# Local attention of a four-layer gated cross-attention kernel: whole loads, 32-row tiles and a maximum pass that runs ahead

## The edit

The local run gets code of its own. All its keys and queries are loaded by eight DMAs into tiles that are free at that time, without the block-wise zeros, so each head uses 32 rows of TensorE by itself (three parts of 8, the extra row, zeros). Scores for maxima are made two heads and both query tiles at a time, 1024 columns to one DVE reduction; maxima of four units are turned and moved by one step ("rows") and four small DMAs. The maximum pass runs LEAD = 7 units ahead of the fills. In the seven last units, which have no maxima of their own to make, the 16 first pieces of the global run are placed. Heads of the local run are turned out at one time, through the exponential's banks, after nine pieces of the global run's unit 1.

The diff, cut to its core:

```diff
-        self.order = "" if self.local else HIDDEN if mask else PLAIN
-        self.turn, self.ahead, self.late = (2, 5, 0) if self.local else (3, 9, 1) if mask else (3, 9, 1)
...
-        self.fills = PAIRS * self.kt
+        self.fills = HG if self.local else PAIRS * self.kt
         self.c = QT * PAIRS * len(self.chunks)
-        self.uses = self.c + 1
+        self.uses = 0 if self.local else self.c + 1
...
 LOCAL = 1
+LEAD = 7
+GLOBAL_FROM = UNITS - LEAD
...
+def local_uses():
+
+    out = []
+    for n in range(UNITS):
+        out += [("scores", n, 0), ("scores", n, 1)]
+        if n % HG == 0 and n:
+            out.append(("rows", n // HG - 1, 0))
+    return out + [("rows", B - 1, 0)]
...
+        m16_loc = sb("m16_loc", [P, B, QT, HG, HG], F16)
...
+        half16 = lambda m: m.bitcast(F16)[:, 0:HG * S].rearrange("p (n q) -> p n q", q=S)
+        kl = [kp2[0][:, 0:HG * S].rearrange("p (n q) -> p n q", q=S), kp2[1][:, 0:HG * S].rearrange("p (n q) -> p n q", q=S),
+              half16(wfcT[:, :]), half16(wprT[:, :, :].rearrange("p c d -> p (c d)"))]
+        ql = ([half16(w_up[i][:, :]) for i in range(2)]
+              + [half16(w_dn[i][:, :, :].rearrange("p c d -> p (c d)")) for i in range(2)])
+        ms_loc = on[:, :, :].rearrange("p t d -> p (t d)").bitcast(F16)[0:HG * HG, 0:B * S].rearrange("p (b q) -> p b q", q=S)
...
+            def local_loads():
+
+                sp.wait_ge(zeroed, 16 * B)
+                for b in range(B):
+                    sp.dma_start(ql[b], q_d[1][HG * b:HG * b + HG].rearrange("n p q -> p n q")).then_inc(lin[b], 16)
+                    sp.dma_start(kl[b], k_d[LOCAL][HG * b:HG * b + HG].rearrange("n p q -> p n q")).then_inc(lin[b], 16)
+
+            def local_maxima():
+
+                for b in range(B):
+                    sp.wait_ge(lp_free, ROWS_AT[b] + 1)
+                    for i in range(HG):
+                        at = R * i + KQ
+                        sp.dma_start(ql[b][at:at + 1, :, :], ms_loc[HG * i:HG * i + HG, b, :]).then_inc(lms_in[b], 16)
...
             def loads_start(r):
                 pass1(r, 0, 0)
                 pass1(r, 1, 1)
-                if r.u0:
+                if r.layer == 1:
+                    local_maxima()
+                    sp.wait_ge(fill, RUNS[LOCAL].fill0 + HG * HG)
+                elif r.u0:
                     sp.wait_ge(fill, r.fill0)
                 pass2(r, 0, 0)
...
+            def local_attention(r):
+                def evac(n):
+                    act.wait_ge(pv, FREE_PT + r.step0 + (n + 1) * r.kt)
+                    act.activation(o_all[:, n, :], po[:, 0:S], ACT.Copy).then_inc(o_ok, 1)
+
+                for n in range(UNITS):
+                    if n >= 2:
+                        act.wait_ge(pv, FREE_PT + r.step0 + (n - 1) * r.kt)
+                    for i in range(HG):
+                        act.wait_ge(fill, r.fill0 + n * r.fills + i + 1)
+                        act.activation(el[n % 2][:, i, :], pe_[(n * r.fills + i) % 3][:, :], ACT.Exp).then_inc(exped, 1)
+                    if n:
+                        evac(n - 1)
+                evac(UNITS - 1)
...
+            def local_maxima():
+
+                for w, (kind, n, z) in enumerate(USES):
+                    dve.wait_ge(lp, w + 1)
+                    if kind == "scores":
+                        dve.tensor_reduce(m16_loc[:, n // HG, :, 2 * z:2 * z + 2, n % HG].rearrange("p q e -> p e q"),
+                                          pa[w % 2][:, :, :].rearrange("p e (q n) -> p e q n", q=QT),
+                                          AX.X, ALU.max, negate=True).then_inc(lp_free, 1)
+                    else:
+                        dve.tensor_copy(ms_loc[:, n, :], pa[w % 2][:, 0, :].bitcast(F16)[0:HG * HG, 0:S]
+                                        ).then_inc(lp_free, 1)
...
+                        if after_first and r.layer == 1 and at == r.ahead:
+                            heads_out(RUNS[LOCAL])
...
-                bank = lambda T: PB[T % 4].rearrange("p (h c) -> p h c", c=R)
+                bank = lambda T: PB[4 * r.local + T % 4].rearrange("p (h c) -> p h c", c=R)
...
+                def local_scores(w):
+
+                    kind, n, z = USES[w]
+                    b, g = n // HG, n % HG
+                    if w >= 2:
+                        pe.wait_ge(lp_free, w - 1)
+                    if kind == "rows":
+                        pe.wait_ge(lp_free, SCORED[n])
+                        for qt in range(QT):
+                            ins = pe.transpose(pa[w % 2][:, 0, :].bitcast(F16)[0:HG * HG, qt * P:qt * P + P],
+                                               m16_loc[:, n, qt, :, :].rearrange("p i n -> p (i n)"), ident16[:, :])
+                        ins.then_inc(lp, 1)
                         return
+                    if g == 0 and z == 0:
+                        pe.wait_ge(lin[b], 32)
+                    for e in range(PAIRS):
+                        rows_ = slice(R * (PAIRS * z + e), R * (PAIRS * z + e) + R)
+                        for qt in range(QT):
+                            ins = pe.matmul(pa[w % 2][:, e, qt * S:qt * S + S], ql[b][rows_, g, qt * P:qt * P + P],
+                                            kl[b][rows_, g, :], start=True, stop=True)
+                    ins.then_inc(lp, 1)
+
+                def local_fill(l, n, i):
+
+                    b, g, f = n // HG, n % HG, HG * n + i
+                    pe.wait_ge(exped, FREE_EXP + l.fill0 + f - 2)
+                    if g == 0 and i == 0:
+                        pe.wait_ge(lms_in[b], 16 * HG)
+                    rows_ = slice(R * i, R * i + R)
+                    for t in range(LKT):
+                        ins = pe.matmul(pe_[f % 3][:, t * S:t * S + S], kl[b][rows_, g, t * P:t * P + P], ql[b][rows_, g, :],
+                                        start=True, stop=True)
+                    ins.then_inc(fill, 1)
+
+                def local_product(l, n):
+
+                    pe.wait_ge(vg_ok, l.u0 + n + 1)
+                    pe.wait_ge(o_ok, l.u0 + n + 1)
+                    pe.wait_ge(exped, FREE_EXP + l.fill0 + HG * (n + 1))
+                    for t in range(LKT):
+                        for j in range(HG):
+                            ins = pe.matmul(po[R * j:R * j + R, 0:S], vg[n % 2][:, t, j, :],
+                                            el[n % 2][:, j, t * S:t * S + S], start=(t == 0), stop=(t == LKT - 1))
+                        ins.then_inc(pv, 1)
+
+                def local_attention(l):
+
+                    done, early = BEFORE[LEAD], r.pieces(first=True)
+                    for w in range(done):
+                        local_scores(w)
+                    for n in range(UNITS):
+                        last = BEFORE[n + 1 + LEAD] if n < GLOBAL_FROM else len(USES)
+                        local_fill(l, n, 0)
+                        local_fill(l, n, 1)
+                        local_fill(l, n, 2)
+                        if n:
+                            local_product(l, n - 1)
+                        if done < last:
+                            local_scores(done)
+                        local_fill(l, n, 3)
+                        for w in range(done + 1, last):
+                            local_scores(w)
+                        done = last
+                        at = [max(0, (m - GLOBAL_FROM) * len(early) // (UNITS - GLOBAL_FROM)) for m in (n, n + 1)]
+                        if at[1] and not at[0]:
+                            pe.wait_ge(lp_free, len(USES))
+                        for k, j in early[at[0]:at[1]]:
+                            piece(0, 0, k, first=True)
+                    local_product(l, UNITS - 1)
+
+                if r.layer == 1:
+                    local_attention(RUNS[LOCAL])
+                else:
+                    for k, j in r.pieces(first=True):
+                        piece(0, 0, k, first=True)
+                        if r.mask and j < KT:
+                            mask_turn(j)
                 for k in range(r.ahead):
                     piece(1, 1, k)
+                if r.layer == 1:
+                    heads_out(RUNS[LOCAL], range(0, NT))
+                    pe.wait_ge(o_n, NT * LOCAL + NT)
...
+                if tiles[0] == 0 and not r.local:
                     pe.wait_ge(score_free, FREE_SCORE + r.use0 + UNITS * r.uses)
+                elif r.local:
+                    pe.wait_ge(exped, FREE_EXP + r.fill0 + UNITS * r.fills)
```

More of the change, by code:

```diff
@@ L91, in __init__ @@
         self.local = nk == S
-        self.order = "" if self.local else HIDDEN if mask else PLAIN
-        self.turn, self.ahead, self.late = (2, 5, 0) if self.local else (3, 9, 1) if mask else (3, 9, 1)
-        self.tail, self.gap = 3, 2
+        self.order = HIDDEN if mask else PLAIN
+        self.turn, self.ahead, self.late = (3, 9, 1) if mask else (3, 9, 1)
         self.chunks = chunk_cols(nk)
         self.kt = (nk + P - 1) // P
-        self.fills = PAIRS * self.kt
```

(45 more changed lines are left out.)

20 lines of the change are left out of this document (12 added, 8 removed).

## The computation

```python
# layer 1, heads split as (B, 16, tokens, 8)
q = _heads(local_hidden, q_w, q_b)
k_l = _heads(local_hidden, k_w, k_b)
v_l = _heads(local_hidden, v_w, v_b)
attn_l = jax.nn.softmax(jnp.einsum('bhqd,bhkd->bhqk', q, k_l) * SCALE, axis=-1)
out_l = jnp.einsum('bhqk,bhkd->bhqd', attn_l, v_l)
...
attn_g = jax.nn.softmax(jnp.einsum('bhqd,bhkd->bhqk', q, k_g) * SCALE, axis=-1)
out_g = jnp.einsum('bhqk,bhkd->bhqd', attn_g, v_g)
g = jax.nn.sigmoid(gate)
out = g * out_l + (1.0 - g) * out_g
...
return out @ out_w.T + out_b
```

## Where the time went without the edit

| | before |
|---|---|
| median of 3 runs | 1746.88 us (1746.49 to 1747.47) |
| profiled execution, its own time | 1748.62 us |
| its span in the profile | 1746.9 us |
| mean granted TensorE clock | 0.893 |
| PE busy | 1541.6 us (88%) |
| DVE busy | 1313.9 us (75%) |
| ACT busy | 1167.7 us (67%) |
| POOL busy | 147.0 us (8%) |

### One profiled run, no edit

The page is one execution under the profiler, slowest core; times in us unless marked ns, Lnnn a source line. Parts: engine busy times, 40 slices in busy tenths (PEclk is TensorE's granted clock), DMA queues, the critical chain, the costliest instruction groups (busy, mean ns, idle before and its releaser), DMA issues.

```text
span 1746.9 us, 46570 instructions
## 1 busy us (share of the span) xinstructions
PE 1541.6 (88%) x15481; PEld 656.9 (38%) x15481; DVE 1313.9 (75%) x2284; ACT 1167.7 (67%) x2209; POOL 147.0 (8%) x242
## 2 busy tenths in 40 slices
PE   5699999977776999997798699999878999999967
PEld 4423333355112333333575333333353444444345
DVE  6599999356446999992686699999347888888258
ACT  3269999732441889895596289999643777777636
POOL 5000000012000000000231000000010000000012
PEclk9689999988555999998698799999986999999879
DMA  9821212106111121210020611221152111111001
GB/s 272 272 63 55 63 54 63 49 0 198 37 36 56 54 61 55 63 54 25 25 86 18 204 53 54 63 63 53 39 150 73 56 42 53 42 52 33 24 13 37
DMA packets 90147, 120.66 MB, mean 69 GB/s; under 512 B 20823, under 2 KB 62318, under 8 KB 90062
## 3 DMA queue, kind: packets, MB, share of 16 engines
q1 hardware_dynamic: 86686, 110.63, 21.4%
q0 software_dynamic: 2432, 7.94, 1.4%
q10 hardware_dynamic: 944, 0.93, 0.2%
HBM read 85.05 MB, written 34.23 MB: 68 GB/s over the span
## 4 chain that ended last, share of the span: by engine, by line
PE 64%; DVE 17%; issue 8%; DMA 4%; SPq 4%; ACT 2%; POOL 1%; DVEq 0%; ACTq 0%; POOLq 0%
PE pv_bank L1494 22%; DVE mx L1044 12%; PE exp_ring L1482 11%; PE score_ring L1456 6%; PE exp_ring L1474 4%; PE score_ring L1452 4%; PE score_ring L1671 3%; PE exp_ring L1682 3%; PE exp_ring L1479 3%; DMA qp<-ms 2%; DMA k_d<-k2c 2%; PE score_ring L1377 1%; PE exp_ring L1384 1%; PE score_ring L1584 1%; ACT early L818 1%
## 5 line engine op out<-in xcount | busy, mean ns | idle before, releaser
L818 ACT ACTIVATE early<-exp_ring 128x512 f32<-128x512 f32 (+1 forms) x1728 | 920.5, 599 | 281.0 <-PE exp_ring L1482 162.6
L1044 DVE TENSOR_REDUCE mx<-score_ring 128x2 f32<-128x802 f32 (+2 forms) x832 | 743.9, 962 | 65.6 <-PE score_ring L1456 65.4
L1494 PE MATMUL pv_bank<-early,vg 128*32 128x256 f32 (+1 forms) x6912 | 562.2, 404 | 0.7 <-issue 0.2
L1456 PE MATMUL score_ring<-kp,qp 64*128 64x400 f16 (+2 forms) x1664 | 347.5, 359 | 45.9 <-DVE mx L1044 37.3
L1482 PE MATMUL exp_ring<-qp,kp 64*128 64x512 f16 (+1 forms) x1312 | 347.8, 401 | 35.5 <-DMA qp<-ms 33.0
L1494 PEld LDWEIGHTS pv_bank<-early,vg 128*32 128x32 f32 (+1 forms) x6912 | 145.6, 109 | 254.7 <-issue 130.5
L1482 PEld LDWEIGHTS exp_ring<-qp,kp 64*128 64x128 f16 (+1 forms) x1312 | 101.4, 95 | 240.8 <-ACT early L818 164.1
L1456 PEld LDWEIGHTS score_ring<-kp,qp 64*128 64x128 f16 x1664 | 84.1, 95 | 220.1 <-DVE mx L1044 185.1
L1452 PE MATMUL score_ring<-kp,qp 64*64 64x400 f16 (+1 forms) x1024 | 137.6, 356 | 12.5 <-DVE mx L1037 8.8
L1474 PE MATMUL exp_ring<-qp,kp 64*64 64x512 f16 x832 | 129.7, 399 | 2.8 <-DMA qp<-ms 2.8
L1479 PE MATMUL exp_ring<-ctxT,mask_eye 64*64 64x512 f16 x800 | 125.8, 384 | 0.0
(11 more groups left out here) (242 smaller groups left out, 1354.0 us busy)
## 6 DMA issues: line engine op xcount, KB each, us to landing
kp<-k_d SPq DMA_DIRECT2D x128, 400.2 KB
k_d<-k1c SPq DMA_DIRECT2D x32, 400.2 KB, 6.7
qp<-q_d SPq DMA_DIRECT2D x640, 12.0 KB
ctxT<-ctxT_d SPq DMA_DIRECT2D x12, 800.5 KB, 6.0
k_d<-k2c SPq DMA_DIRECT2D x16, 400.2 KB, 7.4
k_d<-v_loc POOLq DMA_DIRECT2D x12, 400.2 KB, 8.7
ctxT_d<-ctxT SPq DMA_DIRECT2D x4, 800.5 KB, 7.1
o_all<-in_ctx SPq DMA_DIRECT2D x4, 768.0 KB
```

The source lines that it names most:

```text
L818: act.activation(pt[g][0:rows_, 2 * h:2 * h + 2, :], bank[0:rows_, :].rearrange("p (i q) -> p i q", q=S), ACT.Exp).then_inc(exped, 1)
L1044: dve.tensor_reduce(dst, src, AX.X, ALU.max).then_inc(score_free, 1)
L1456: ins = pe.matmul(pa[slot][:, z, 0:w], qp1[par][rows_, i, qt * P:qt * P + P], kp1[par][rows_, at:at + w], start=True, stop=True)
L1494: ins = pe.matmul(po[R * j:R * j + R, 0:S], vg[par][0:rows_, s, j, :], pt[g][0:rows_, j, :], start=(s == 0), stop=(s == r.kt - 1))
```

## Forecast, written ahead of the run

It took local units as bound by waits for maximum, row transfer and exponential, no engine full. Local run 84 us instead of 114.5 saves 30, hidden global maxima 12, sum 42: 1705 us, from 1690 to 1718.

## On the chip

The kernel now needs 2.8% less time.

The changed kernel takes 1700.16 us (median of four runs, 1690.96 to 1704.45) against 1747.18 us before; the ratio is 0.9723, 95% interval 0.9679 to 0.9768, so it is faster by 2.3 to 3.2%.

A forecast was written before the change was run, and what follows sets the result against it.

The forecast's parts named there:

- The serial loop of the forecast: Local run before the change: each unit waits in turn for maximum, row transfer and exponential, 6.48 us, no engine full.
- The row's transfer comes off the chain: Local units: maxima run seven units ahead, so the row transfer no longer holds a unit; no separate size given.
- Prologue of 16 us, as fifteen maxima of 1.1 us: Before the local loop: fifteen added steps, each a maximum over twice the elements, estimated 1.1 us each, 16 us.
- Nine units of 3.3 us at half clock, then seven of 4.2: Local loop: nine units take 30 us; the last seven, with two or three global steps each, another 30 us.
- 32-row tiles run side by side: Local run's TensorE matmuls: assumed to overlap on 32-row tiles; otherwise some 12 us less saved.
- The price of 12 us for the other case: Local run, if 32-row tiles do not run side by side: some 12 us less saved.
- Heads turned out in 8 us: End of the local run: turning out the heads stays at 8 us, as from 535.40 to 543.93.
- Hidden global maxima, 12 us: Start of the global run: its 16 first maxima, most of 15.37 us, become hidden, saving 12 more.
- If the clock rises, 10 us more: Local loop: if TensorE's clock rises in the denser loop, ACT alone holds units and 10 us more are saved.
- The way to the other side: Local run: 32-row matmuls serialise at half clock, units stay 6.5 us, prologue and loads outweigh hidden maxima: 1752 us; slower 0.03.

The follow-up runs named there:

- one whose trace shows 1.00 through the whole loop: Changed kernel plus idle matmuls in the prologue, heads turned out between global steps, earlier row step, lead of 6 units: 1701.62 us, ratio 0.973.

## Afterwards

### Why the prediction was right

The forecast was 1705 us, within 1690 to 1718; the kernel takes 1700.16, 47 less than before. The sum came out, but of the cause it saw only a part, and some of its terms hit by luck. The main cause is that DMAs no longer hold the local units. The forecast had a unit of the kernel before wait in turn for the maximum, the small transfer of its row and the exponential, 6.48 us with no engine full. Those 6.48 us are set by the queue that issues DMAs. A unit issued twelve, ten loads and the two of the row, one after the other: 5.5 us, and the rest gaps of at most 0.66 between them. With idle matmuls in TensorE's waits its clock rose to 0.71 to 0.92, and a unit still took 6.48 us. The serial loop of the forecast lay just below, at 5.67 us, as the first unit without further loads shows. With the row's transfer and its two issues left out of the kernel before, units took 5.17 us and the kernel 24 us less, half of the gain. The change takes loads, row issues and the wait off the unit, and the run is then held by its engines: units of 3.75 us (one in four 4.67) while TensorE's clock is at half, and 2.40 to 3.37 at full clock. The other half has to do with 32-row tiles (18 to 25 us more without them) and hidden global maxima (11.5 us more without that); these figures overlap, since the clock is in each, and do not add up.

- **"The row's transfer comes off the chain": right in direction, the reason only half seen.** With the transfer left out, the kernel before took 1723.65 us; that also took two of the queue's twelve issues away. In the kernel before a row was ready at 492.61 us and its issue began at 493.44, behind the loads. With idle matmuls in TensorE's waits the time was the same (ratio 0.9988, 0.9971 to 1.0006). So loading all keys and queries by eight DMAs is part of the gain. How the 24 us divide between the transfer's wait and the queue is open; the single load was not tried alone.
- **Prologue of 16 us, as fifteen maxima of 1.1 us: the size right, the reason luck.** From the first maximum (431.18) to the first fill (446.87) it took 15.7, and a step there took 1.13 us. But the first fill waits for the first rows: their four DMAs are issued from 443.08 us, and the last lands at 446.73. TensorE was through with the fifteen steps at about the same time, 446.34. With a lead of five units, which makes eleven steps, the first fill came no sooner (17.1 us behind the first score, against 16.1 and 17.2). That the lead itself is needed was not argued: with five units instead of seven the kernel took 1722.35 us, and TensorE waited 11.0 us for the rows of later batches.
- **Nine units of 3.3 us at half clock, then seven of 4.2: mis-sized, and the errors cancelled.** The product's row of 1.01 us was one of two per unit; the whole takes 1.86. That makes the half-clock unit 3.75, and from the first product to the tenth it took 35.8 us (450.21 to 486.00), not 30. The last seven were expected at half clock; they ran mostly at full clock, at 2.40 to 3.37 there, and took 18.7 us (to 504.72), not 30. The loop took 57.9 us where 60 were forecast.
- **32-row tiles run side by side: right.** With all heads on the same rows a unit took 5.39 us instead of 3.75, and the kernel 1718.52. The price of 12 us for the other case was too low: it is 18 to 25.
- **Heads turned out in 8 us: too low.** At half clock it took 10.5 (511.73 to 522.27). With idle matmuls that kept the clock at 1.00 it took 7.0: the clock sets it.
- **Hidden global maxima, 12 us: right.** With these steps put back behind the loop, and idle matmuls in both prologues, the stretch from first local score to first global fill grew from 80.5 to 92.0 us, 11.5; behind the loop the clock was not the same in both.
- **"If the clock rises, 10 us more": about right in size.** The forecast kept half clock to the end of the loop; in the changed kernel the clock rose within it. In one trace it rose at 490 us, in another of the same kernel at 462, and the first global fill came 10.4 us earlier; the spans were 1702.7 and 1687.8 us.
- **The way to the other side** (matmuls in series, units at 6.5 us) did not come about: even in series, units take 5.39.

The first maximum came 1.7 us later than before (431.18 against 429.47). The wait that ends last there is for a store of keys, in the stretch where the eight loads run beside it (DMA share 1.04 instead of 0.87 from 415 to 425 us); that the loads delay it was not tried.

### What to carry to other kernels

When no engine is full in a loop, count the issues of the DMA queue as if it were an engine: twelve small DMAs of 0.3 to 0.6 us each held a unit at 6.48 us whatever TensorE's clock was. Look whether data that is ready waits for its issue; here a row waited 0.8 us. A pass whose result has to travel through a DMA pays if it runs far enough ahead to hide the whole trip (seven units here, five cost 22 us), and the prologue that this costs can be given back by putting the next stage's first steps into the loop's tail, where they took 11.5 us off the end. Where a row of a chain or a group stands for part of a step, count its instructions before it goes into a sum.

### What was not expected of the hardware

The same program runs from 1689.65 to 1704.45 us, in the main by when TensorE's clock rises. In one trace the engine was busy 8.5 to 9.7 of each 10 us from 450 to 490 us at a granted clock of 0.50 (1.2 GHz). In another the clock was at 1.00 (2.4 GHz) from about 462 us on, with the same busy share before it (8.79 from 450 to 460 in both). With all heads on the same 32 rows TensorE was busy 9.96 to 10.00 of each 10 us from 450 to 500 us, and the clock stayed at 0.50. With idle matmuls in prologue, first four units and tail the clock stayed at 1.00 from 440 to 510 us in the trace. A higher clock is not a faster kernel by itself: the kernel before gained nothing measurable from it (ratio 0.9988), and one whose trace shows 1.00 through the whole loop took 1701.62 us; why is open.
